# Two group-norm convolution layers: part of each normalisation moved to ScalarE, one statistics image to VectorE

### Which function is being tuned?

```python
xp = gn(x) + pe                                       # layer 0, pe: (1, C, H, 1)
x_cat = concatenate([xp, xp[:, :, :H - 1, :]], axis=2)
x = x + conv(x_cat, weight, VALID, groups=C) + bias   # weight: (C, 1, H, 1)
x = x + conv(gn(x), k, padding=1, groups=C)           # layer 1, k: (C, 1, 3, 3)
# gn: (g - mean) / sqrt(var + 1e-5) over the 12 channels, 56 rows and 56 columns of a group
```

### Which lines change?

GpSimd normalises images 0 to 13 of every unit and layer; ScalarE normalises images 14 and 15, as scale * x + shift, where GpSimd first makes the shift (mean times scale, negated) in a small instruction of its own. The semaphore of a finished normalisation becomes two, and all who waited for the one wait for both (ScalarE's mean for GpSimd's alone). In the statistics of layer 0 ScalarE takes 8 images in place of 9 and VectorE 8 in place of 7; by the split in thirds VectorE's groups at channels 4, 5 and 6 of a phase go from 2, 2, 3 images to 2, 3, 3.

```diff
-ACT_IMAGES = (9, 8)
+ACT_IMAGES = (8, 8)
+POOL_IMAGES = 14
...
+        SHIFT = [[sb(f"SHIFT{l}_{k}", [128, NB - POOL_IMAGES]) for k in range(2)] for l in range(2)]
...
 # VectorE, scale(l, u)
                 if u >= 2:
-                    dve.wait_ge(xn_ready[l], u - 1)
+                    dve.wait_ge(xn_pool[l], u - 1)
+                    dve.wait_ge(xn_act[l], u - 1)
...
 # TensorE, centre(q) and layer0(n), first channel of a unit
-                    pe.wait_ge(xn_ready[1], u + 1)
+                    pe.wait_ge(xn_pool[1], u + 1)
+                    pe.wait_ge(xn_act[1], u + 1)
...
 # ScalarE
+            def normalise(l, u):
+                act.wait_ge(shift_ready[l], u + 1)
+                for b in range(POOL_IMAGES, NB):
+                    last = nc.scalar.activation(normalised(l, u)[:, :, b, :], X[u % NX][:, :, b, :], ACT.Identity,
+                                                bias=SHIFT[l][u % 2][:, b - POOL_IMAGES:b - POOL_IMAGES + 1],
+                                                scale=SCALE[l][u % 2][:, b:b + 1])
+                last.then_inc(xn_act[l], 1)
...
                     copy_rows((v + 1) // 2)
                     if v <= 1:
                         place_rows((v + 1) // 2)
+                if exists(v - 2):
+                    normalise(1, v - 2)
                 if exists(v - 1):
                     statistics(1, v - 1, range(6, 8))
...
                 if exists(v + 2):
                     squares(0, v + 2)
+                if exists(v + 1):
+                    normalise(0, v + 1)
+                if exists(v + 2):
                     statistics(0, v + 2, range(7, ACT_IMAGES[0]))
...
 # GpSimd, normalise(l, u)
+                if u >= 2:
+                    pool.wait_ge(xn_act[l], u - 1)
                 pool.wait_ge(scale_ready[l], u + 1)
-                for b in range(NB):
+                nc.gpsimd.tensor_tensor(SHIFT[l][u % 2][:], NEG[l][u % 2][:, POOL_IMAGES:], SCALE[l][u % 2][:, POOL_IMAGES:],
+                                        ALU.mult).then_inc(shift_ready[l], 1)
+                for b in range(POOL_IMAGES):
                     last = nc.gpsimd.tensor_scalar(normalised(l, u)[:, :, b, :], X[u % NX][:, :, b, :],
                                                    NEG[l][u % 2][:, b:b + 1], SCALE[l][u % 2][:, b:b + 1],
                                                    ALU.add, ALU.mult)
-                last.then_inc(xn_ready[l], 1)
+                last.then_inc(xn_pool[l], 1)
```

More of the change, by code:

```diff
@@ L91, in residual_convs @@
         scale_ready = [sem(f"scale{l}_ready") for l in range(2)]
-        xn_ready = [sem(f"xn{l}_ready") for l in range(2)]
+        shift_ready = [sem(f"shift{l}_ready") for l in range(2)]
+        xn_pool = [sem(f"xn{l}_pool") for l in range(2)]
+        xn_act = [sem(f"xn{l}_act") for l in range(2)]
         rows_done = [sem(f"rows_done{s}") for s in range(2)]
@@ L307, in layer0 @@
                 if n % CG == 0:
-                    pe.wait_ge(xn_ready[0], u + 1)
+                    pe.wait_ge(xn_pool[0], u + 1)
+                    pe.wait_ge(xn_act[0], u + 1)
                     pe.wait_ge(rows_placed[u // 2 % 2], 64 * (u // 4 + 1))
@@ L417, in mean @@
                 if u >= 2:
-                    act.wait_ge(xn_ready[l], u - 1)
+                    act.wait_ge(xn_pool[l], u - 1)
                 nc.scalar.activation(NEG[l][u % 2][:], total[:, :, 1], ACT.Copy)
```

### What did one profiled run look like?

One profiled execution on the slowest core, in us unless ns is written; L12 is line 12 of the kernel. 1 busy time (PEld: TensorE's weight loads), 2 busy tenths in 40 slices (PEclk: granted clock), 3 DMA queues, 4 the chain that ended last, 5 costly groups with the idle time before them and its releaser, 6 DMA issues.

```text
span 1469.0 us, 46542 instructions
## 1 busy us (share of the span) xinstructions
PE 1417.3 (96%) x17152; PEld 972.9 (66%) x17152; DVE 1228.6 (84%) x2118; ACT 1134.5 (77%) x5026; POOL 1234.4 (84%) x2058
## 2 busy tenths in 40 slices
PE   1789999999999999999999999999999999999998
PEld 1356666766666766666776666676666677666665
DVE  2588898898888888889889888888888988988873
ACT  5688888787888788788878888878878887888640
POOL 2589889888988988988988998898898898899852
PEclk9899999999999999999999999999999999999999
DMA  9438878888888888888888888888888788888433
GB/s 376 157 110 296 281 277 283 297 290 292 284 275 288 291 286 300 290 277 283 283 289 294 300 292 272 285 287 289 299 291 278 281 284 295 289 299 292 164 141 151
DMA packets 124277, 399.80 MB, mean 272 GB/s; under 512 B 17424, under 2 KB 17552, under 8 KB 124048
## 3 DMA queue, kind: packets, MB, share of 16 engines
q1 hardware_dynamic: 123792, 396.81, 77.4%
q10 hardware_dynamic: 256, 0.01, 0.0%
HBM read 220.43 MB, written 176.16 MB: 270 GB/s over the span
## 4 chain that ended last, share of the span: by engine, by line
PE 94%; ACT 2%; POOL 1%; DVE 1%; DMA 1%; issue 0%; ACTq 0%; SPq 0%; DVEq 0%
PE conv L292 29%; PE conv L301 20%; PE conv L313 17%; PE conv L284 17%; PE sums L328 3%; PE sums L340 3%; PE sums L353 2%; PE sums L331 2%; POOL XN L496 1%; PE sums L343 1%; ACT SKIP L404 1%; ACT SKIP L405 1%; DMA X<-x 1%; ACTq L442 0%; DVE X L235 0%
## 5 line engine op out<-in xcount | busy, mean ns | idle before, releaser
L496 POOL TENSOR_SCALAR XN<-X,NEG,SCALE 128x336 f32<-128x336 f32 x2048 | 1233.5, 621 | 207.9 <-PE conv L301 146.4
L292 PE MATMUL conv<-XN,W 64*56 64x448 f32 x3072 | 818.3, 541 | 0.0
L301 PE MATMUL conv<-XN,W 64*56 64x432 f32 x3072 | 774.9, 528 | 0.0
L313 PE MATMUL conv<-XN,W 64*56 64x448 f32 x3072 | 745.7, 544 | 5.0 <-DVE X L235 5.0
L284 PE MATMUL conv<-XN,W 64*56 64x448 f32 x3072 | 725.8, 544 | 2.1 <-POOL XN L496 1.8
L404 ACT ACTIVATE SKIP<-X 128x336 bf16<-128x336 f32 x1088 | 513.4, 472 | 164.5 <-DVE X L235 116.0
L244 DVE TENSOR_TENSOR X<-conv,X 128x896 f32<-128x896 f32 x384 | 416.2, 1084 | 162.3 <-PE conv L301 161.9
L405 ACT ACTIVATE SKIP<-X 128x336 bf16<-128x336 f32 x1088 | 511.4, 470 | 0.0
L235 DVE TENSOR_TENSOR X<-conv,X 128x896 f32<-128x896 f32 (+1 forms) x512 | 428.9, 849 | 14.6 <-PE conv L313 14.4
L214 DVE BATCH_NORM_STATS2 ST<-X 128x6 f32<-128x336 f32 x960 | 424.4, 494 | 5.7 <-DMA X<-x 5.6
L292 PEld LDWEIGHTS conv<-XN,W 64*56 64x56 f32 x3072 | 309.0, 126 | 92.1 <-issue 6.0
(11 more groups left out here) (26 smaller groups left out, 480.2 us busy)
## 6 DMA issues: line engine op xcount, KB each, us to landing
X<-x SPq DMA_DIRECT2D x384, 448.0 KB, 4.9
out<-X SPq DMA_DIRECT2D x384, 448.0 KB, 3.5
W<-w SPq DMA_DIRECT2D x32, 1008.0 KB, 7.1
W<-w SPq DMA_DIRECT2D x32, 336.0 KB, 4.7
W<-ROWS SPq DMA_DIRECT2D x120, 1.3 KB, 2.8
PE<-pe SPq DMA_DIRECT2D x1, 220.0 KB, 7.2
W<-ROWS ACTq DMA_DIRECT2D x8, 1.3 KB, 3.4
```

The source lines that it names most:

```text
L292: nc.tensor.matmul(conv1[q // 2 % 2][TILES[s][1], q % 2, 0:N], W1[u // 2 % 2][TILES[1 - s][0], c, 2 - 2 * s, :], normalised(1, u)[TILES[1 ...
L301: nc.tensor.matmul(bank[:, :, 1 - s:V - s], W1[u // 2 % 2][TILES[1 - s][0], c, 2 * s, :], normalised(1, u)[TILES[1 - s][0], c, :, s:V - 1 ...
L313: nc.tensor.matmul(conv0[cols, n % 3, 0:N], W0[u // 2 % 2][rows, c, :], normalised(0, u)[rows, c].rearrange("p b v -> p (b v)"), start=Tru ...
L496: last = nc.gpsimd.tensor_scalar(normalised(l, u)[:, :, b, :], X[u % NX][:, :, b, :], NEG[l][u % 2][:, b:b + 1], SCALE[l][u % 2][:, b:b + ...
```

### How fast was the old version?

| | before |
|---|---|
| time, median of 3 runs | 1469.94 us (1469.39 to 1472.06) |
| time of the profiled execution | 1470.78 us |
| its span | 1469.0 us |
| PE busy | 1417.3 us (96%) |
| PEld (weight loads) busy | 972.9 us (66%) |
| DVE busy | 1228.6 us (84%) |
| ACT busy | 1134.5 us (77%) |
| POOL busy | 1234.4 us (84%) |
| mean granted clock of TensorE | 0.996 |

### What was predicted before the run?

VectorE's queue, which frees the PSUM bank TensorE waits for, was taken as the bound. 61 phases x 0.41 = +25 us, ramp about -3 us: 1470 + 22 = 1492 us, 8 in 10 between 1482 and 1498.

### Faster or slower?

The kernel now needs 2.0% more time.

The changed kernel takes 1499.2 us (1498.3 to 1501.48), the kernel before 1469.66 us in the same runs (1469.19 to 1472.06): a ratio of 1.020, 95% interval 1.0182 to 1.0218, so it is 29.5 us slower. Its profiled execution took 1498.33 us, with a span of 1496.5 us, 27.5 us longer than that of before.

What follows compares the result with a forecast made beforehand.

Steps and rivals of the forecast that it cites:

- One bn_stats of 0.41 us: VectorE's group at channel 5, ahead of the layer-1 adds: the added image delays TensorE's centre matmul 0.41 us a phase.
- the second add: VectorE's bank add of 741.80 us, ending 742.89: claimed to hold TensorE's centre matmul of 742.94, which then moves 0.41 us.
- The steady sum: All full phases: 61 x 0.41 us of added bn_stats on VectorE, claimed +25 us.
- The ramp term: Start of the run: first statistics end 0.9 us sooner, first normalisations 1.2 us shorter each, together about -3 us.
- ScalarE's term: ScalarE's queue: four images of about 0.38 us gained, one of 0.93 lost, +0.6 us a phase, absorbed by its waits.

### Why was the prediction right about the cause and wrong about the size?

**The main cause.** One bn_stats of 0.41 us was added to VectorE's queue ahead of the two adds that free layer-1 PSUM banks. From channel 4 to channel 8 of a phase VectorE has next to no idle time (in the changed kernel 0.03 us a phase at most, on average), so both adds come later by as much. TensorE waits for them before its centre matmuls, the first matmuls of a layer-1 channel (L284 before, L290 after): in the changed kernel that of channel 8 starts 0.06 us after the first of them, and that of channel 10 starts 0.05 us after the second. With this image alone moved to VectorE the kernel took 1492.9 us, 23.4 us more than the kernel before; with the same image on VectorE but behind those adds it took 1469.1 us, no change from before. So the place in the queue costs the 23.4 us, and in the other place, where VectorE waits for TensorE anyway, the same work costs nothing. The prediction named this step, its 0.41 us and its place, and it held. It had only the second add hold TensorE; with the image alone moved, three quarters of the delay show at the first.

**The steady sum came out, in part by luck.** It was forecast as 61 x 0.41 = 25 us. The regular phases of the changed kernel, from the seventh group of statistics sums on, came out 24.6 us longer: two phases last 44.27 us where they lasted 43.42. But the prediction gave the split of the normalisation no cost there, and alone it costs 15.0 us. The sum holds only because the other delay is the longer one and covers it, which the prediction did not say.

**The ramp term failed.** The ramp is the time up to the regular phases. The prediction gave it -3 us, because the first statistics end 0.9 us sooner and GpSimd's normalisations are 1.2 us shorter. It became +3.0 us in the profiled execution (98.11 us for 95.15), 6 of the 7 us by which the forecast was low. The first half of the step is true: with the statistics image alone the regular phases begin at 92.6 us against 95.2 before, and GpSimd's part of the first layer-1 normalisation is ready at 82.15 us where all sixteen images were ready at 84.26. But the step took GpSimd's end for the end of the normalisation. With the split, TensorE waits for both engines, and ScalarE does its two images only behind the statistics that stand ahead of them in its queue. GpSimd, ScalarE and TensorE of the changed kernel at the first layer-1 channel, then TensorE of the kernel before:

```profile
73.71 8.44 POOL L520 TENSOR_SCALAR XN<-X,NEG,SCALE 128x336 f32<-128x336 f32 x14
```

```profile
84.53 1.21 ACT L440 ACTIVATE XN<-X,SHIFT,SCALE 128x336 f32<-128x336 f32 x2
```

```profile
85.83 1.75 PE L290 MATMUL conv<-XN,W 64*56 64x448 f32 x4 [3.38 <-issue]
```

```profile
84.31 0.96 PE L284 MATMUL conv<-XN,W 64*56 64x448 f32 x4 [1.82 <-POOL XN L496]
```

GpSimd's part is ready at 82.15 us, ScalarE's at 85.74, and TensorE starts at 85.83. The page's "issue" is this wait: TensorE waits on several semaphores here, and the profile names no releaser. The kernel before started the same matmul at 84.31 us, 1.52 us earlier, and the kernel with the statistics image alone at 81.74.

**The clock came on top.** The other 1.44 us of the ramp come behind that matmul: from it to the regular phases it is 12.28 us, where it was 10.84. TensorE's granted clock in that stretch, first of the kernel before, then of the changed one (columns: us of the window, busy and count of each engine, PEclk, DMA share, GB/s):

```profile
84.00:88.00 4.00, 3.69 (x46) 2.09 (x46) 3.22 (x8) 4.00 (x19) 4.00 (x8) 1.00 0.02 4
88.00:92.00 4.00, 4.00 (x58) 3.22 (x58) 2.80 (x4) 3.45 (x18) 4.00 (x7) 1.00 0.00 0
```

```profile
84.00:88.00 4.00, 2.17 (x8) 1.09 (x12) 3.58 (x9) 4.00 (x17) 4.00 (x8) 0.67 0.00 0
88.00:92.00 4.00, 4.00 (x61) 2.51 (x57) 0.07 (x1) 1.82 (x10) 2.73 (x5) 0.90 0.01 4
```

The changed kernel lost 4 x 0.33 + 4 x 0.10 = 1.7 us of full clock there, an estimate; that is 3.4 us at 1.2 GHz in place of 2.4. The first four centre matmuls took 1.75 us and not 0.96, and TensorE records no further idle time before the regular phases. The two kernels with only the statistics image moved bear this out. They start this matmul at 81.74 us (image ahead of the adds) and at 81.82 (behind them), and with a granted clock of 1.00 in the first, and of 0.77 and 0.80 in the second (80 to 84 and 84 to 88 us), they reach the regular phases at 92.57 and at 94.34. TensorE had stood idle 2.22 us before the matmul in the first and 1.95 in the second, so the length of the wait alone does not decide it; what brought the clock down is not shown.

**ScalarE's term was mis-sized.** The prediction put a normalised image at 0.38 us, the pace of the statistics passes, and said that ScalarE's waits, such as 1.48 us before a mean, absorb the +0.6 us a phase that this makes. The instruction took 654 ns, and two in a row 1.21 us, the second starting 0.56 us behind the first; four of them less the 0.93 us of the image given away is +1.3 us. Nor did the waits absorb it: they lie elsewhere in its queue than the images for which TensorE waits. The Trainium skill, ScalarE: Activation LUTs, section What ACT_TABLE_LOAD costs, gives an ACTIVATE of N elements 186 ns + 0.833 N, and about 93 ns more for each scale or bias that is a per-partition operand. For N = 336 that is an estimate of 466 ns without and 652 ns with both, and the trace agrees: 472 and 470 ns for the two statistics passes, 654 ns for this one.

**Why the mis-sized term hid, and why the parts don't add.** With the normalisation split alone the kernel took 1489.7 us, +20.2 us, 15.0 of them in the steady phases. The split and the image together cost 29.5 us and not 43.6, and the steady phases only 24.6 and not 15.0 + 23.4. The starts of TensorE's centre matmuls show where each delay lies. The table has the time from the matmul of the channel before to that of the channel named, summed over phases 6 to 59, as a difference from the kernel before (us; "all" is the twelve channels together):

| kernel | 1 | 6 | 7 | 8 | 10 | all |
|---|---|---|---|---|---|---|
| statistics image alone | 0.0 | -0.1 | +0.1 | +16.2 | +5.2 | +21.4 |
| normalisation split alone | +8.0 | +20.2 | -5.8 | -0.8 | -6.2 | +14.8 |
| changed | 0.0 | +19.2 | -5.7 | +6.5 | +3.0 | +22.7 |
| changed, ScalarE's layer-1 images first | 0.0 | -0.1 | 0.0 | +16.5 | +5.2 | +21.7 |
| changed, statistics image behind the adds | +2.7 | +23.9 | -6.2 | -0.8 | -7.0 | +11.9 |

Channel 6 is where TensorE begins a new unit of layer 1. There, with the split, the matmul starts less than 0.2 us after the end of ScalarE's second image in 49 of the 54 phases, both with the split alone and in the changed kernel, and GpSimd's part had been ready for 2 us or more. With the split alone that is the +20 us, of which channels 7 and 10 give 12 back: TensorE is late by then, and VectorE's add holds channel 10 no longer. The +8.0 us at channel 1 are the wait at the sums behind ScalarE's ninth statistics image. VectorE's delay shows at channels 8 and 10. In the changed kernel VectorE runs with next to no gap through all this, so its adds end at nearly the same time whether TensorE was held at channel 6 or not: a TensorE that was held there waits so much less at channel 8. The longer of the two delays sets the phase. Where ScalarE's images were moved forward in the changed kernel, the wait at channel 6 went and came back at channels 8 and 10, and the pair stayed at 44.22 us; where VectorE's image was moved behind the adds, the pair fell to 43.85 and not to 43.4, as ScalarE's delay then showed. No run made both moves, so it is not shown that the split would then be free.

**What is left.** The median difference is 29.5 us and that of the profiled executions 27.5 us: the profiled execution of the kernel before was 1.1 us above its median, that of the changed kernel 0.9 us below. Of the changed kernel's four executions, two took 1498.3 us with a mean granted clock of 0.995, the others 1500.1 and 1501.5 us with 0.993.

The profile's busy shares would have misled here. TensorE shows 96% before and after; the loss sits between the starts of its matmuls, under ends that are modelled. The Trainium skill, Perfetto Trace Analysis, section Identifying the Most-Contended Engine, calls the matmuls' busy share no good measure for TensorE and names the busy share of its weight loads instead, beside MFU (the matmul work done as a share of the peak). The trace agrees as far as the weight loads go: their share fell from 66% to 64% while the matmuls' stayed at 96%.

### What carries over to other kernels?

Price a moved instruction by where it lands in its new engine's queue: find the next result of that queue that another engine starts on at once, and see whether there is idle time before it. If there is none the instruction costs its full length every round, and if it can stand behind that result it may cost nothing. When a result is split over two engines, its time is that of the later one, and the helper's part comes out only behind all that stands before it in its own queue. Two delays don't add where the longer covers the shorter; repairing one shows the other.

### What did the runs show that I had not expected?

An image normalised on ScalarE (scale and bias from SBUF, 128x336) took 654 ns, against 470 to 472 ns for a statistics pass over the same elements. In a row it costs 0.56 us an image (two took 1.21 us), where GpSimd needs 0.60 us (fourteen took 8.44 us). So the split moved work to an engine that is hardly faster at it.
